# Attention with a head norm: variance and Newton step as two-column instructions, square of the guess on ScalarE

### Which function is being tuned?

```python
p1 = attn_map(q[:, :, :, 0], k[:, :, :, 0])      # causal softmax, 512 x 512
p2 = attn_map(q[:, :, :, 1], k[:, :, :, 1])
p = p1 - lam * p2
o = jnp.einsum('bhqk,bkhe->bqhe', p, v)
rms = jax.lax.rsqrt(jnp.mean(o * o, axis=-1, keepdims=True) + EPS)
o = o * rms * subln_w * (1.0 - LAMBDA_INIT)
return o.reshape(B, S, H * D) @ out_w.T + out_b
```

### What does the change do?

The variance of both heads becomes one tensor_tensor of two columns in place of two tensor_scalar instructions. The square of the guess is made by ScalarE (a third small activation behind Ln and Exp), into a buffer that now has two turns; VectorE then multiplies it by the variance in one instruction and makes the factor in one more, where it had two and two. ScalarE scales the heads after one wait in place of two. The coefficient of the second map is a scalar_tensor_tensor, with one column as its tensor operand, in place of a tensor_scalar with two pointer operands. The arithmetic is the same.

```diff
         def guess(m):
-            act.wait_ge(S["var_done"], 2 * m + 2)
+            act.wait_ge(S["var_done"], m + 1)
             nc.scalar.activation(rms[:, m % 2, :], var[:, m % 2, :], ACT.Ln, scale=2.0) \
                 .then_inc(S["ln_done"], 1)
             act.wait_ge(S["ln_done"], m + 1)
             nc.scalar.activation(rms[:, m % 2, :], rms[:, m % 2, :], ACT.Exp, scale=-0.5) \
-                .then_inc(S["guess_done"], 1)
+                .then_inc(S["root_done"], 1)
+            act.wait_ge(S["root_done"], m + 1)
+            nc.scalar.activation(tmp[:, m % 2, :], rms[:, m % 2, :], ACT.Square).then_inc(S["guess_done"], 1)
 
         def scale_heads(m):
 
+            act.wait_ge(S["rms_step"], 2 * m + 2)
             for h in range(2):
-                act.wait_ge(S["rms_step"], 2 * m + h + 1)
...
-            nc.vector.tensor_scalar(coef[:, one_], rinv[:, one_], s["neglam"][:, :], sums[:, 0:1],
-                                    ALU.mult, ALU.mult).then_inc(S["comb_step"], 1)
+            nc.vector.scalar_tensor_tensor(coef[:, one_], rinv[:, one_], s["neglam"][:, :], sums[:, 0:1],
+                                           ALU.mult, ALU.mult).then_inc(S["comb_step"], 1)
...
         def variance(m):
             dve.wait_ge(S["sq_done"], 3 * m + 3)
-            for h in range(2):
-                nc.vector.tensor_scalar(var[:, m % 2, h:h + 1], msq[:, m % 2, h:h + 1],
-                                        nrm[:, m % 2, h:h + 1], None, ALU.add).then_inc(S["var_done"], 1)
+            nc.vector.tensor_tensor(var[:, m % 2, :], msq[:, m % 2, :], nrm[:, m % 2, :], ALU.add) \
+                .then_inc(S["var_done"], 1)
 
         def refine(m):
 
             dve.wait_ge(S["guess_done"], m + 1)
-            for h in range(2):
-                guess = rms[:, m % 2, h:h + 1]
-                nc.vector.tensor_scalar(tmp[:, h:h + 1], guess, guess, var[:, m % 2, h:h + 1],
-                                        ALU.mult, ALU.mult).then_inc(S["var_step"], 1)
-            for h in range(2):
-                dve.wait_ge(S["var_step"], 2 * m + h + 1)
-                nc.vector.tensor_scalar(fac[:, m % 2, h:h + 1], tmp[:, h:h + 1], 1.5, rms[:, m % 2, h:h + 1],
-                                        ALU.subtract, ALU.mult).then_inc(S["rms_step"], 1)
+            nc.vector.tensor_tensor(tmp[:, m % 2, :], tmp[:, m % 2, :], var[:, m % 2, :], ALU.mult) \
+                .then_inc(S["rms_step"], 1)
+            dve.wait_ge(S["rms_step"], 2 * m + 1)
+            nc.vector.scalar_tensor_tensor(fac[:, m % 2, :], tmp[:, m % 2, :], 1.5, rms[:, m % 2, :],
+                                           ALU.subtract, ALU.mult).then_inc(S["rms_step"], 1)
```

More of the change, by code:

```diff
@@ L560, in attend_and_scan @@
     rms = sb("rms", [P, 2, 2])
-    tmp = sb("rms_tmp", [P, 2])
+    tmp = sb("rms_tmp", [P, 2, 2])
     nrm = sb("nrm", [P, 2, 2])
@@ L593, in attend_and_scan @@
              "proj_done", "proj_hi", "proj_lo", "scores_done", "max_done", "exp_done", "comb_step", "probs_done",
-             "pt_done", "pt_hi", "pt_lo", "pv_done", "sq_done", "var_done", "var_step", "ln_done", "guess_done",
+             "pt_done", "pt_hi", "pt_lo", "pv_done", "sq_done", "var_done", "ln_done", "root_done", "guess_done",
              "rms_step", "head_done", "ot_done", "ot_hi", "ot_lo", "out_done", "acc_done",
@@ L1252, in ahead_scaled @@
             .then_inc(S["bias_scaled"], 1)
-        at, eye = tmp[:, 0:1], s["ident"][:, :]
+        at, eye = tmp[:, 0, 0:1], s["ident"][:, :]
         nc.vector.tensor_tensor(at, eye[:, VB_ROWS[0]:VB_ROWS[0] + 1], eye[:, VB_ROWS[1]:VB_ROWS[1] + 1], ALU.add) \
```

### What did one profiled run look like?

The page is one execution under the profiler, slowest core; times in us unless marked ns, Lnnn a source line. Parts: engine busy times, 40 slices in busy tenths (PEclk is TensorE's granted clock), DMA queues, the critical chain, the costliest instruction groups (busy, mean ns, idle before and its releaser), DMA issues.

```text
span 1613.4 us, 23141 instructions
## 1 busy us (share of the span) xinstructions
PE 1397.1 (87%) x7536; PEld 1139.5 (71%) x7536; DVE 1294.5 (80%) x2377; ACT 1045.1 (65%) x2411; POOL 1137.9 (71%) x613
## 2 busy tenths in 40 slices
PE   3655789999999989899989899986579998998996
PEld 1213678877888978788878788874367676776784
DVE  4898688998888998888989899898548577486575
ACT  3888466766666767667657666664458567577474
POOL 1335489888889987789988799998576266266263
PEclk8777889999999999999999999998799999999998
DMA  5485636667856675765666765675342122112121
GB/s 166 151 292 205 187 93 172 172 153 170 215 150 138 173 178 155 210 150 126 177 189 168 188 161 123 159 188 107 113 143 79 27 94 77 59 60 65 31 68 60
DMA packets 130313, 225.50 MB, mean 140 GB/s; under 512 B 11704, under 2 KB 61376, under 8 KB 128656
## 3 DMA queue, kind: packets, MB, share of 16 engines
q1 hardware_dynamic: 120400, 188.36, 36.9%
q0 software_dynamic: 9792, 35.66, 14.2%
HBM read 145.99 MB, written 77.99 MB: 139 GB/s over the span
## 4 chain that ended last, share of the span: by engine, by line
PE 40%; DVE 23%; issue 12%; POOL 11%; ACT 8%; DMA 5%; SPq 1%; POOLq 0%; DVEq 0%; ACTq 0%
PE banks L607 10%; PE banks L609 9%; PE banks L608 9%; POOL act_buf L1976 5%; DVE negmax L1118 3%; PE banks L1522 3%; DMA x_lo<-scratch_xs 3%; PE banks L1523 2%; PE banks L1524 2%; DVE state L1178 2%; DVE prob L1132 2%; DVE banks L423 1%; DVE banks L2051 1%; DVE qT_lo L1108 1%; ACT banks L944 1%
## 5 line engine op out<-in xcount | busy, mean ns | idle before, releaser
L1311 POOL TENSOR_TENSOR state<-state,Cn 128x1024 f32<-128x1024 f32 x100 | 244.9, 2449 | 74.9 <-DVE state L1178 74.0
L1976 POOL TENSOR_TENSOR act_buf<-act_buf,wb 128x512 f32<-128x512 f32 x128 | 165.5, 1294 | 172.3 <-ACT act_buf L1882 170.2
L1286 POOL TENSOR_TENSOR state<-dtu_sb,Bn 128x1024 f32<-128x1024 f32 x103 | 249.1, 2419 | 27.3 <-DMA Bn<-scratch_bc 25.5
L1178 DVE TENSOR_TENSOR_SCAN state<-banks,state 128x512 f32<-128x512 f32 x206 | 249.8, 1213 | 2.6 <-ACT banks L998 1.8
L998 ACT ACTIVATE banks<-dt_sb,negA 128x512 f32<-128x512 f32 x256 | 177.1, 692 | 91.0 <-DVE state L1178 72.7
L607 PE MATMUL banks<-x_hi,w_hi 128*128 128x512 f32 (+1 forms) x512 | 190.1, 371 | 47.1 <-DVE qT_lo L1108 13.3
L609 PE MATMUL banks<-x_hi,w_lo 128*128 128x512 f32 (+1 forms) x512 | 180.8, 353 | 0.0
L608 PE MATMUL banks<-x_lo,w_hi 128*128 128x512 f32 (+1 forms) x512 | 180.3, 352 | 0.0
L607 PEld LDWEIGHTS banks<-x_hi,w_hi 128*128 128x128 f32 x512 | 103.0, 201 | 68.6 <-issue 27.8
L2051 DVE TENSOR_TENSOR banks<-banks,act_buf 128x512 f32<-128x512 f32 x136 | 94.3, 694 | 49.9 <-POOL act_buf L1976 26.1
L2041 DVE TENSOR_TENSOR hid_lo<-banks,hid_hi 128x512 fp32r<-128x512 f32 x136 | 93.7, 689 | 46.2 <-ACT hid_hi L1894 44.3
(11 more groups left out here) (226 smaller groups left out, 4592.8 us busy)
## 6 DMA issues: line engine op xcount, KB each, us to landing
scratch_y<-state POOLq DMA_DIRECT2D x52, 512.0 KB, 5.9
x_hi<-scratch_xs SPq DMA_DIRECT2D x32, 512.0 KB, 5.8
x_lo<-scratch_xs SPq DMA_DIRECT2D x32, 512.0 KB, 9.2
Cn<-scratch_bc SPq DMA_DIRECT2D x64, 256.0 KB, 3.8
Bn<-scratch_bc SPq DMA_DIRECT2D x64, 256.0 KB, 4.1
scratch_acc<-acc_sb SPq DMA_DIRECT2D x64, 256.0 KB, 2.1
wb<-scratch_wT SPq DMA_DIRECT2D x64, 256.0 KB, 3.3
acc_sb<-scratch_acc SPq DMA_DIRECT2D x48, 256.0 KB, 3.1
```

The costliest lines, as they stand in the source:

```text
L1178: nc.vector.tensor_tensor_scan(row, dA[:, :], row, 0.0, ALU.mult, ALU.add) \
L1286: nc.gpsimd.tensor_tensor(ring(k), dtu[:, 2 * h:2 * h + 2, :], Bn[:, state % NB, :].unsqueeze(1).broadcast_to([P, 2, T]), ALU.mult).then_i ...
L1311: nc.gpsimd.tensor_tensor(to, ring(k), Cn[:, state % NB, :].unsqueeze(1).broadcast_to([P, 2, T]), ALU.mult).then_inc(S["gated"], 1)
L1976: nc.gpsimd.tensor_tensor(act_[:, N % 3, :], act_[:, N % 3, :], wb[:, E % 3, :], ALU.mult) \
```

### How long did it take before?

| | before |
|---|---|
| time, median of 3 | 1614.82 us |
| span of the profiled execution | 1613.4 us |
| attention with the scan, in it | about 176 to 1119 us |
| busy share of the span: PE, DVE, ACT, POOL | 87%, 80%, 65%, 71% |
| one of L1147 (variance), x128 | 203 ns |
| one of L1155 (guess squared times variance), x128 | 265 ns |
| one of L1159 (factor), x128 | 208 ns |
| one of L1129 (coefficient), x128 | 273 ns |
| one tensor_tensor of VectorE with one column (L1254), x1 | 147 ns |
| one Ln or Exp of two columns on ScalarE (L971, L974), x64 each | 199 and 203 ns |
| in the block of rows 2: ScalarE's Exp of the guess started and took | 659.18, 0.20 us |
| chain of waits, 200 to 1100 us: the three matmul lines of `three` (L607 to L609) | 17.0%, 15.4%, 15.4% |
| DVE in the same chain: L1118, L1178 (`state`), L1132, L1108 | 4.8%, 3.6%, 3.1%, 2.4% |

### What was predicted before the run?

TensorE, busy 849.9 of 900 us, was taken to lead, waiting in places for VectorE; a quarter of VectorE's 31 us saved gave 1614.8 - 8 = 1607 us, 8 times in 10 between 1597 and 1616 us.

### Did it help?

Change in run time: +14.6%.

The changed kernel took 1851.21 us (median of 4, 1845.71 to 1855.75) where the kernel before took 1614.8 us (median of 4, 1612.21 to 1616.51): ratio 1.146, 95% interval 1.143 to 1.149. It is 236 us slower. The profiled execution has a span of 1853.9 us (before: 1613.4).

The account below looks back on a forecast made before the run.

Parts of the forecast that it names:

- A one-column tensor_tensor took 147 ns, so 0.12 us for the new variance and 0.40 us for the new pair: Head norm on VectorE: new variance and pair replace 0.25 and 0.61 us, saving 0.34 us per block, 22 us over 64.
- The coefficient takes 0.07 us less: Second map's coefficient and the variance on VectorE: one pointer fewer saves 0.07 us each, 128 times, 9 us more.
- A square of 0.20 us on ScalarE is in time: ScalarE, attention: square adds 0.20 us per block, 13 us in all; ending some 0.25 us later should still be in time.
- The path that I named for a slower outcome: Attention: longer guess delays VectorE's refinement and ScalarE's outputs 0.25 us per block; a third reaches TensorE, 1620 us; slower: 0.10.
- 31 us leave VectorE, a quarter reaches the end: Attention stage: about 31 us come off VectorE's list, of which a quarter, 8 us, shortens the kernel.

### Why was the prediction wrong?

**Main cause.** The new VectorE instructions take two tensors from SBUF, the on-chip memory of the core, where the old ones took one and the rest as pointers or constants. Whenever such an instruction meets a tensor_tensor of GpSimd, which lasts about 2.4 us, it stands until that has ended; GpSimd was busy 809 us of the attention stage's 943 in the kernel before. Three of the four new instructions were mostly held: the variance took 1.56 us at the mean, the coefficient of the second map 1.16 us, the product of squared guess and variance 1.69 us, in place of 0.20 to 0.27 us for each instruction replaced. The exchanged instructions kept VectorE busy 262 us longer, and the kernel became 236 us slower, 1851.2 us against 1614.8 us. With every second tensor operand turned into a pointer operand (in the head norm one column at a time) and all else of the change kept, it took 1616.3 us against 1615.0 us. With GpSimd made to fill its buffers with a constant in place of the scan's products and sums, the changed kernel took 1575.2 us against 1578.2 us for the kernel before with the same fills (one execution each), and the coefficient 0.22 us in place of 1.16 us.

The Trainium skill, page "SBUF — State Buffer", section "SBUF: two separate sides", says under "Who interferes with whom" that a VectorE instruction with two SBUF inputs contends with a GpSimd instruction that reads SBUF, not with one that only writes it. The same section says that whichever of the two starts first keeps the shared ports for its whole length, and that the other is blocked. The traces fit both: of the new instructions in the changed kernel, 229 of the 230 that took over 0.4 us end within 0.04 us of the end of a GpSimd tensor_tensor, and with fills no coefficient was held. That it is the reading which counts is the page's account: a fill differs from a tensor_tensor in more than that, and no run isolates it. The pointer forms took 0.20 to 0.27 us beside a GpSimd at full work.

**"A one-column tensor_tensor took 147 ns, so 0.12 us for the new variance and 0.40 us for the new pair": this step failed.** The pair is the product and the factor behind it. The 147 ns were those of a single instruction, also with two SBUF operands, at 30.30 us, when no GpSimd instruction was running: the last had ended at 30.23 us. The form was the right one, the place was not, and the prediction put the wait for GpSimd at nothing. The new variance measured 1.56 us at the mean and the pair 1.69 + 0.18 us. The estimate holds where nothing contends: with fills on GpSimd, the variance and the product took 0.15 us each at the median and the factor 0.16 us.

**The warning was in the trace before.** `w_lo`, a scalar_tensor_tensor with both tensors in SBUF, had this line (min/median/max ns), while an instruction of the same width with one operand in PSUM, `hT_lo`, stayed near one duration:

```profile
L1080 DVE SCALAR_TENSOR_TENSOR w_lo<-w_stage,w_hi x32: 679/815/2856, 31.1 to 859.5; 128x512 fp32r<-128x512 f32 x32
```

```profile
L1164 DVE TENSOR_TENSOR hT_lo<-banks,hT_hi x64: 677/680/691, 212.6 to 1121.5; 128x512 fp32r<-128x512 f32 x64
```

`w_lo` is made 24 times in the attention stage. In the kernel before, 15 of the 24 took over 0.75 us, up to 2.86; in the same kernel with fills on GpSimd all 24 took 0.68 us. One place in the kernel before, VectorE and then GpSimd:

```profile
622.68 1.22 DVE L1080 SCALAR_TENSOR_TENSOR w_lo<-w_stage,w_hi 128x512 fp32r<-128x512 f32 x1
```

```profile
620.98 2.38 POOL L1286 TENSOR_TENSOR state<-dtu_sb,Bn 128x1024 f32<-128x1024 f32 x1
623.31 2.85 POOL L1311 TENSOR_TENSOR state_more<-state_more,Cn 128x1024 f32<-128x1024 f32 x1
```

It takes 0.54 us more than its shortest 0.68, and ends 0.54 us after GpSimd's instruction (623.90 against 623.36). The GpSimd instruction behind it, 2.85 us in place of the median 2.39, would fit being delayed in its turn; no run isolated that. A group whose longest is four times its shortest, at one shape, is to be explained before its form is used elsewhere. The small instructions that were replaced had only one tensor operand each, the rest being pointers and constants, and their spread was a few ns.

**"The coefficient takes 0.07 us less": this failed for the same reason.** With fills on GpSimd it took 0.22 us against 0.27, so 0.05 us less. In the changed kernel it took 1.16 us, and the coefficient's change alone made 1669.7 us, 3.4% slower.

**"A square of 0.20 us on ScalarE is in time": right.** It took 0.204 us, and the kernel with pointer operands, which keeps it, took 1616.3 us against 1615.0 (ratio 1.001, interval 0.9995 to 1.002). The path that I named for a slower outcome, a guess that comes later because of this square and ends at 1620 us, was the wrong one.

**"31 us leave VectorE, a quarter reaches the end": the sign was wrong for the first, and the second was never tested.** VectorE got 262 us more. The 31 us were well sized for the case without contention: with fills on GpSimd, VectorE's busy time in the stage fell by 34 us. The time fell by 3 us there, between single runs, in which 3 us cannot be told from nothing. Nor does a share from savings carry over to additions. The coefficient alone put 105 us on VectorE and cost 55 us; the head norm alone put 196 us on it and cost 193 us; both together 262 and 236 us. VectorE's idle time in the stage was 117 us before and 73, 118 and 98 us in these three, so the larger losses did not begin where idle time ran out. Why so much less of the coefficient's time reached the end is open. The head norm's factor is what ScalarE waits for before it scales the heads, and that wait grew from 16.8 us to 153.9 with the head norm alone and 59.6 with the coefficient alone; no run separates this from the rest.

### What carries over to other kernels?

Before giving a VectorE instruction a second tensor operand in SBUF, look at what GpSimd does at that moment: beside a tensor_tensor of GpSimd the instruction costs at least what is left of GpSimd's, however small it is itself. A pointer operand of one column, or an operand in PSUM, did not pay this, and two such instructions (two variances of 0.20 us) were far cheaper than one that does both columns (1.56 us). Take the price of an instruction from one of the same operand kinds in the same stage, and look at the spread of a group, not at its mean alone.

### What did the runs show of the hardware?

- A scalar_tensor_tensor on 128x1 took 0.219 us at the least and 2.4 us at the most in the changed kernel, 3.5 us with the coefficient alone changed, in one form and shape. The longest stood through two GpSimd instructions in a row.
- Which one of a row is held depends on where GpSimd's instructions fall: with both changes the product was held (1.69 us) and the factor free (0.18 us), with the head norm alone the product took 0.46 us and the factor 2.10 us.
- Fills did not hold VectorE's two-tensor instructions: GpSimd, most of its work fills, was busy 811 us of 904, and the coefficient took 0.219 to 0.223 us. The 24 `w_lo` instructions of 128x512 in the stage took 0.68 us each beside fills, and 0.68 to 2.86 us beside tensor_tensors.
